# Another order of work in the attention units, a halved first block and SyncE padding in the scatter stage

**Trace summary.** How to read it: one execution, slowest core, us unless ns; L and a number is a source line. 1 busy time by engine, 2 the same in 40 slices (tenths; PEclk the granted TensorE clock), 3 DMA queues, 4 the chain that set the end, 5 groups by cost and what they waited for, 6 DMA issues and landing times.

```text
span 1929.1 us, 34416 instructions
## 1 busy us (share of the span) xinstructions
PE 1687.0 (87%) x10133; PEld 938.3 (49%) x10133; DVE 1462.9 (76%) x4709; ACT 1045.6 (54%) x2307; POOL 894.5 (46%) x886
## 2 busy tenths in 40 slices
PE   4434299999999989989999999999999998998797
PEld 3434156666675644444444444444444444443266
DVE  5655133333345699999999999999999998999766
ACT  1110033333333367767777777777777776776552
POOL 2766600000023056666666566566566566565300
PEclk9555599999999999999999999999999998999999
DMA  5766433333235235434434434434434434443389
GB/s 173 268 254 242 143 98 109 107 108 95 88 87 108 76 81 88 73 70 86 82 64 102 82 63 105 78 61 100 82 64 100 81 65 92 74 79 73 109 284 350
DMA packets 191740, 218.91 MB, mean 113 GB/s; under 512 B 60568, under 2 KB 154011, under 8 KB 189517
## 3 DMA queue, kind: packets, MB, share of 16 engines
q1 hardware_dynamic: 178892, 182.68, 40.2%
q0 software_dynamic: 12672, 34.10, 5.4%
HBM read 95.70 MB, written 76.69 MB: 89 GB/s over the span
## 4 chain that ended last, share of the span: by engine, by line
PE 61%; DVE 15%; DMA 5%; SPq 3%; issue 2%; ACT 2%; DVEq 0%
PE c_ps L1012 11%; PE c_ps L930 11%; PE c_ps L951 10%; PE c_ps L964 9%; PE c_ps L912 6%; DVE c_ps L1181 6%; PE c_ps L1030 6%; DVE c_ps L1151 4%; DMA at_qst<-c_mpart 3%; PE c_ps L1080 2%; SPq L762 2%; PE c_ps L920 2%; PE c_ps L1004 1%; PE c_ps L1022 1%; ACT at_prob L1293 1%
## 5 line engine op out<-in xcount | busy, mean ns | idle before, releaser
L1293 ACT ACTIVATE at_prob<-c_ps 128x512 f32<-128x512 f32 (+2 forms) x1248 | 655.2, 568 | 284.9 <-DVE c_ps L1181 255.3
L1181 DVE TENSOR_TENSOR c_ps<-c_ps,att_bias 128x240 f32<-128x240 f32 (+2 forms) x896 | 376.4, 439 | 43.9 <-PE c_ps L951 43.9
L1151 DVE CUSTOM_DVE_ANT_1 c_ps<-c_ps,att_biasT 128x512 f32<-128x512 f32 x600 | 404.0, 700 | 0.5 <-PE c_ps L930 0.5
L951 PE MATMUL c_ps<-at_qst,at_kst 99*128 99x512 bf16 (+3 forms) x1152 | 323.2, 335 | 48.0 <-DMA at_qst<-c_mpart 41.8
L964 PE MATMUL c_ps<-at_prob,c_vst 128*32 128x512 f32 (+3 forms) x3072 | 321.2, 497 | 4.8 <-ACT at_prob L1293 3.0
L930 PE MATMUL c_ps<-at_kst,at_qst 96*128 96x512 bf16 (+3 forms) x1152 | 308.2, 330 | 1.8 <-ACT c_rest L1276 0.8
L1012 PE MATMUL c_ps<-ffn_wgu,ffn_xT 128*128 x544 | 258.7, 598 | 3.2 <-ACT ffn_xT L1334 2.6
L1400 POOL TENSOR_TENSOR c_ra<-c_qkf,att_cos 128x512 f32<-128x512 f32 x64 | 81.5, 1274 | 377.3 <-ACT c_qkf L1267 377.1
L1207 DVE SCALAR_TENSOR_TENSOR ffn_th<-ffn_th,c_ps 128x256 f32<-128x256 f32 x136 | 57.3, 421 | 254.8 <-ACT ffn_th L1340 254.8
L1156 DVE TENSOR_REDUCE c_mp<-c_ps 128x1 f32<-128x512 f32 (+3 forms) x352 | 222.4, 632 | 0.0
L951 PEld LDWEIGHTS c_ps<-at_qst,at_kst 99*128 99x128 bf16 x1152 | 99.4, 98 | 240.7 <-ACT at_prob L1293 85.5
(11 more groups left out here) (146 smaller groups left out, 2444.6 us busy)
## 6 DMA issues: line engine op xcount, KB each, us to landing
at_qst<-c_part SPq DMA_DIRECT2D x144, 128.0 KB, 3.9
at_kst<-c_part SPq DMA_DIRECT2D x144, 128.0 KB, 4.9
ffn_x<-queue_x SPq DMA_DIRECT2D x136, 128.0 KB, 2.0
tiles_y<-ffn_y SPq DMA_DIRECT2D x136, 128.0 KB, 1.7
at_xb<-in_x SPq DMA_DIRECT2D x8, 1024.0 KB, 6.2
xT<-a_xT SPq DMA_DIRECT2D x8, 1024.0 KB, 11.9
att_xT<-xT SPq DMA_DIRECT2D x8, 1024.0 KB, 5.5
gate<-at_z SPq DMA_DIRECT2D x32, 256.0 KB
```

The source lines that it names most:

```text
L951: ins = M.matmul(st_ps[:, at:at + e - c], kst[j][0:KROWS + MROWS, h, kt * P:(kt + 1) * P], qst[j][0:KROWS + MROWS, h, kt * P + c:kt * P + ...
L1151: ins = V.tensor_tensor_reduce(out=scores, in0=scores, in1=table, scale=1.0, scalar=LOWEST, op0=ALU.add, op1=ALU.max, accum_out=out[:, h, ...
L1181: V.tensor_tensor(near, near, bias[:, j * G + h:j * G + h + per, 0:w], ALU.add).then_inc(biased, 1)
L1293: nc.scalar.activation(prob[:, at:at + per, c:e], bank(u, "piece", q)[:, 0:per * (e - c)].rearrange("p (h k) -> p h k", h=per), ACT.Exp).t ...
```

**Starting point.**

| what | us |
|---|---|
| time, median of 3 | 1932.14 (1930.03 to 1934.01) |
| the profiled execution, its time | 1930.91 |
| its span in the profile | 1929.1 |
| TensorE busy | 1687.0 (87%) |
| VectorE busy | 1462.9 (76%) |
| ScalarE busy | 1045.6 (54%) |
| GpSimd busy | 894.5 (46%) |

**Task.**

```python
xn = _layernorm(x)                        # x: 8 x 1024 x 256
s = attention(xn)                         # 16 heads of 16, rotary, causal, bias by distance, softmax, Wo
logits = h @ router_weight.T              # h = xn as 8192 tokens, 8 experts
top_v, top_i = jax.lax.top_k(softmax(logits), 2)
final = sum over e of w[:, e] * (silu(gate_e(h)) * up_e(h)) @ down_e
x = x + s * silu(final)
```

**Patch.** In `phase_c` only two lists change: the order of the maximum items and `UNIT`. The transpose `T` goes from the 37th piece to the 33rd, the last `m` from the 33rd piece to the 31st, and `N` stands right behind `B`.

```diff
-        MAXI = [max_items()[n] for n in (0, 5, 4, 3, 2, 1, 15, 19, 7, 21, 25, 9, 10, 8, 14, 11, 13, 20, 16, 6, 35, 31, 17, 29, 12, 23, 22, 28, 30, 34, 33, 27, 32, 24, 36, 26, 18, 37)]
+        MAXI = [max_items()[n] for n in (0, 29, 15, 20, 11, 1, 10, 7, 35, 36, 25, 2, 9, 4, 28, 13, 32, 12, 30, 3, 19, 34, 27, 18, 23, 24, 14, 5, 33, 31, 22, 8, 6, 26, 21, 16, 17, 37)]
-        UNIT = ('mmmL s sm sm sB sm s sm s '
-                'sNmmt smm svm smt sm smmv spmm smx '
-                'sm sm sv smm smv sp sm smmxm '
-                'sm smv smvg sm smmxm sm svm sv '
-                'sm s s sv sTx s svv ')
+        UNIT = ('mmmL sm s sm sBN sm s s sm '
+                'smm s smm s smvmmtmm sv smmm sxm '
+                'smv s s smmmv sm s s spm '
+                'smvtm smvm smp smmx smm smvm sgm sv '
+                'sxT s sv s sx s svv ')
```

```diff
-QCAP = B * S
+QCAP = B * S + P
+        BLOCKS = [(0, 0, T // 2), (0, T // 2, T // 2)] + [(b, 0, T) for b in range(1, B)]
...
-            load(0, 0)
-            load(1, 1)
+            load(0)
...
+            load(1)
...
+            for k in range(NBLK):
+                if k + 2 < NBLK:
+                    sp.wait_ge(xn_ready, TILE0[k + 1])
+                    load(k + 2)
+                store(k)
+                if k >= 1:
+                    for_later(k - 1)
+            sp.wait_ge(pad_ready, 1)
+            for e in range(E):
+                row = nc.sync.value_load(padi[0:1, e:e + 1], min_val=0, max_val=DUMMY - P)
+                sp.dma_start(xs[bass.ds(row, P), :], zero[:]).then_inc(pad_done, 16)
...
-            pool.wait_ge(zero_ready, 1)
-            pool.wait_ge(pad_ready, 1)
-            for e in range(E):
-                nc.gpsimd.indirect_dma_start(
-                    xs[:, :], bass.IndirectOffsetOnAxis(ap=padi[:, e:e + 1], axis=0),
-                    zero[:], None, bounds_check=NROW - 1, oob_is_err=False).then_inc(pad_done, 16)
```

More of the change, by code:

```diff
@@ L114, in phase_a @@
         cnti = sb("cnti", [P, E], I32)
-        pcol = sb("pcol", [P, 1])
         padend = sb("padend", [P, E])
         padf = sb("padf", [P, E])
-        padg = sb("padg", [P, E])
-        padi = sb("padi", [P, E], U32)
+        padi = sb("padi", [1, E], I32)
         tiles = sb("tiles", [1, E])
@@ L150, in phase_a @@
         pad_done = sem("pad_done")
+        lower_ready = sem("lower_ready")
         f_psum = sem("f_psum")
@@ L156, in phase_a, with past_tiles @@
         CST = 16 * 7
[L158 to L166, removed]
+        BLOCKS = [(0, 0, T // 2), (0, T // 2, T // 2)] + [(b, 0, T) for b in range(1, B)]
+        NBLK = len(BLOCKS)
+        TILE0 = [sum(nt for _, _, nt in BLOCKS[:k]) for k in range(NBLK)]
+        def past_tiles(k):
+            return sum(nt for _, _, nt in BLOCKS[k % 2:k:2])
         block = ctx.enter_context(nc.Block())
@@ L171, in _, with load, store @@
         def _(sp):
-            for dst, name in ((wr, "wr"), (ident, "ident"), (lowerf, "lower"),
+            def load(k):
+                b, t0, nt = BLOCKS[k]
+                rows = slice(b * S + t0 * P, b * S + (t0 + nt) * P)
+                sp.dma_start(xb[:, k % 2, 0:nt], x[rows, :].rearrange("(t p) d -> p t d", p=P)
+                             ).then_inc(x_loaded[k % 2], 16)
+            def store(k):
+                b, t0, nt = BLOCKS[k]
+                j = k % 2
+                sp.wait_ge(xT_ready, (TILE0[k] + nt) // 2)
+                sp.dma_start(xT_dram[b, :, :, t0 * P:(t0 + nt) * P], xT[:, j, :, 0:nt * P]).then_inc(xT_stored[j], 16)
+                sp.wait_ge(slot_ready, k + 1)
+                sp.dma_start(slots_dram[b].rearrange("p (c t) -> p c t", c=2)[:, :, t0:t0 + nt],
+                             slot[:, j].rearrange("p (c t) -> p c t", c=2)[:, :, 0:nt]).then_inc(slot_stored[j], 16)
+                sp.dma_start(dl_dram[b, :, t0:t0 + nt], dl[:, j, 0:nt]).then_inc(slot_stored[j], 16)
+            load(0)
+            for dst, name in ((ident, "ident"), (wr, "wr"), (lowerf, "lower"),
                               (rev, "rev"), (eoff, "eoff"), (fone, "fone")):
@@ L200, in for_later @@
             def for_later(blk):
-                sp.dma_start(ffn["wgu"][:, bass.ds(blk, 1)], cst["wgu"][:, bass.ds(blk, 1)]).then_inc(ffn["loaded"], 16)
-                sp.dma_start(ffn["wd"][:, bass.ds(blk, 1)], cst["wd"][:, bass.ds(blk, 1)]).then_inc(ffn["loaded"], 16)
+                sp.dma_start(ffn["wgu"][:, blk:blk + 1], cst["wgu"][:, blk:blk + 1]).then_inc(ffn["loaded"], 16)
+                sp.dma_start(ffn["wd"][:, blk:blk + 1], cst["wd"][:, blk:blk + 1]).then_inc(ffn["loaded"], 16)
                 share = 2 * H // B
-                sp.dma_start(frow_dram[bass.ds(blk * share, share)],
-                             fvec_dram[bass.ds(blk * share, share), :].unsqueeze(1).to_broadcast([share, P, NREL])
+                sp.dma_start(frow_dram[blk * share:(blk + 1) * share],
+                             fvec_dram[blk * share:(blk + 1) * share, :].unsqueeze(1).to_broadcast([share, P, NREL])
                              ).then_inc(f_stored, 16)
             sp.wait_ge(f_stored, 16)
[L210 to L216, removed]
-            for j in range(2):
[L218 to L222, removed]
+            for k in range(NBLK):
[9 more added lines that the diff above has]
+                sp.dma_start(xs[bass.ds(row, P), :], zero[:]).then_inc(pad_done, 16)
+            for j in range(2):
+                sp.wait_ge(xT_stored[j], 16 * ((NBLK + 1 - j) // 2))
+                sp.wait_ge(slot_stored[j], 32 * ((NBLK + 1 - j) // 2))
             sp.wait_ge(f_stored, 16 + 16 * B)
             sp.wait_ge(dummy_done, 16 * E)
+            sp.wait_ge(pad_done, 16 * E)
         @block.gpsimd
@@ L228, in _ @@
             nc.gpsimd.memset(zero[:], 0.0).then_inc(zero_ready, 1)
-            nc.gpsimd.iota(pcol[:], [[0, 1]], channel_multiplier=1,
-                           allow_small_or_imprecise_dtypes=True).then_inc(iota_ready, 1)
             nc.gpsimd.iota(tnum[:], [[1, NX]], channel_multiplier=0,
                            allow_small_or_imprecise_dtypes=True).then_inc(iota_ready, 1)
-            def scatter(blk, j):
-                pool.wait_ge(xn_ready, blk * T + T)
-                pool.wait_ge(slot_ready, blk + 1)
+            for k, (_, _, nt) in enumerate(BLOCKS):
+                pool.wait_ge(xn_ready, TILE0[k] + nt)
+                pool.wait_ge(slot_ready, k + 1)
@@ L237, in scatter @@
                 pool.sem_inc(ppassed, 1)
                 for c in range(2):
-                    for t in range(T):
+                    for t in range(nt):
                         nc.gpsimd.indirect_dma_start(
[L241 to L246, removed]
@@ L248, in _ @@
-            pool.wait_ge(zero_ready, 1)
-            pool.wait_ge(pad_ready, 1)
-            for e in range(E):
-                nc.gpsimd.indirect_dma_start(
-                    xs[:, :], bass.IndirectOffsetOnAxis(ap=padi[:, e:e + 1], axis=0),
-                    zero[:], None, bounds_check=NROW - 1, oob_is_err=False).then_inc(pad_done, 16)
+                            xs[:, :], bass.IndirectOffsetOnAxis(ap=slot[:, k % 2, c * T + t:c * T + t + 1], axis=0),
+                            xn[:, k % 2, t, :], None).then_inc(scattered[k % 2], 16)
@@ L254, in _, with root @@
             for j in range(2):
-                pool.wait_ge(scattered[j], 16 * NT)
-            pool.wait_ge(pad_done, 16 * E)
+                pool.wait_ge(scattered[j], 32 * sum(nt for _, _, nt in BLOCKS[j::2]))
         @block.scalar
         def _(act):
-            def root(blk):
-                act.wait_ge(var_ready, blk + 1)
-                nc.scalar.activation(sd[:], var[:], ACT.Sqrt).then_inc(sd_ready, 1)
+            def root(k):
+                act.wait_ge(var_ready, k + 1)
+                nt = BLOCKS[k][2]
+                nc.scalar.activation(sd[:, 0:nt], var[:, 0:nt], ACT.Sqrt).then_inc(sd_ready, 1)
@@ L264, in _ @@
             root(0)
[L266 to L272, removed]
+            for k, (_, _, nt) in enumerate(BLOCKS):
+                if k >= 2:
+                    act.wait_ge(xT_stored[k % 2], (k // 2) * 16)
+                for c in range(nt // 2):
+                    act.wait_ge(xnT_psum, TILE0[k] // 2 + c + 1)
+                    nc.scalar.copy(xT[:, k % 2, :, c * 256:(c + 1) * 256],
@@ L273, in block_ @@
                                    ps[:, c % 2, :].rearrange("p (k s) -> p k s", k=KD)
                                    ).then_inc(xT_ready, 1)
-                    if c == 2 and not last:
-                        root(blk + 1)
-            pairs(act, block_)
+                    if c == nt // 2 - 2 and k + 1 < NBLK:
+                        root(k + 1)
         @block.vector
@@ L288, in seq @@
                 n[0] += 1
-                v.wait_ge(dve, base[0] + n[0])
+                v.wait_ge(dve, n[0])
                 return ins
-            base = [0]
             seq(V.memset(acum[:], 0.0))
             seq(V.memset(rel[NBUCKET:NBUCKET + 1, :], 1.0))
```

(153 more changed lines are left out.)

**Outcome.** The kernel now needs 4.8% more time.

The changed kernel took 2024.86 us, median of 4 runs (2019.62 to 2033.10), the kernel before 1933.08 us. The ratio is 1.0476 with a 95% interval from 1.0435 to 1.0518: 92 us slower. The prediction was 1898 us with a range of 1880 to 1918 us.

The account below looks back on a forecast made before the run. The prediction took GpSimd's stores to limit the scatter stage and nearly full VectorE (482.32 of 500 us busy) to cap the attention units' gain. Sum: 1932 - 12 - 22 = 1898 us, range 1880 to 1918.

Parts of the forecast that it names:

- The scatter stage: First stage, where GpSimd issues all indirect stores: padding on SyncE and a halved first block were to save 12 us.
- the 10.3 us of padding stores: End of the scatter stage: eight padding stores behind GpSimd's last scatter, 7.9 us busy plus 2.4 us between, would leave.
- The halved first block: Scatter stage: first scatter starts perhaps 9 us earlier than its 33.1 us wait, but little of that was expected to stay.
- TensorE's wait for the maxima's parts at the unit boundaries: Attention units: DMA wait at 29 boundaries, 51.9 us in all, 1.8 us each, expected to go with the earlier transpose.
- 0.7 us a unit, minus 22 us: Attention units: gain expected from the removed wait, under VectorE's limit of 1.25 us a unit and after some starvation.
- The strongest way to slower: Attention units: TensorE stands at the transpose or VectorE at the reciprocal, 1 us more per unit, 1951 us; slower 0.05.

**Why the prediction was wrong.**

Point by point, with what was measured.

**The scatter stage, predicted at minus 12 us: the mechanism held, and the size is within what the runs can tell.** With the scatter stage changed alone, the kernel took 1923.95 us against 1934.90 us, ratio 0.9959 (0.9926 to 0.9993): about 8 us, with an interval from 1 to 14 us. The first expert transpose stands at 231.50 us instead of 240.40 us. With the padding on SyncE, GpSimd ends with its last scatter and the 10.3 us of padding stores are gone. The halved first block was forecast to bring nearly nothing, with two blocks more to route (it is one more: nine instead of eight). It was not run alone; in the whole changed stage the early start was lost again: the first scatter begins at 26.58 instead of 34.55 us, but the second block of 1,024 tokens at 58.68 instead of 56.06 us, and the last scatter is issued at 211.30 instead of 208.21 us.

**The transpose of the maxima moves from piece 37 to 33, so that TensorE's wait for the maxima's parts at the unit boundaries goes: right.** It was 51.9 us in 29 waits and is 0.3 us. In the changed kernel alone this would prove little, as TensorE is held up there by another wait and the parts land 5.3 us after their issue (median) instead of 1.9 us. With the transposes of q and k put back they land after 1.9 us again, and TensorE waits for none.

**What that is worth, predicted at 0.7 us a unit, minus 22 us: wrong.** With the changed order of the maxima but the transposes of q and k and the second splits put back to where they had been (within a piece), the kernel took 1926.12 us, against 1923.95 us for the scatter stage alone; with only the splits left late, 1920.53 us. The ratios to the kernel before, 0.9967 and 0.9914 against 0.9959, have overlapping intervals, so the order by itself shows no gain that these runs can measure. Two units, each from one transpose of the maxima to the next, show what became of the wait: the first in the old order (scatter stage changed alone), the second in the new order with transposes and splits put back. The columns are window, us, then busy us (and instructions) of TensorE, its weight loads, VectorE, ScalarE and GpSimd, granted clock, share of the DMA engines, GB/s.

```profile
1181.30:1217.20 35.90, 34.15 (x243) 16.86 (x242) 34.98 (x115) 26.95 (x57) 23.24 (x24) 1.00 0.43 75
```
```profile
1183.10:1219.80 36.70, 35.35 (x243) 16.47 (x243) 35.00 (x114) 26.61 (x57) 23.14 (x23) 1.00 0.43 73
```

Both are the typical unit of their run (the median is 35.9 and 36.7 us). At the same clock TensorE's idle time fell by only 0.4 us, to 1.35 us, and its busy time for the same 243 matmuls grew by 1.2 us, so that a typical unit became 0.8 us longer and not 0.7 us shorter. That the average is still about the same (37.0 and 37.2 us) goes with the old order's uneven units: its clock was below 1.00 in 10 of 31 units, of up to 39.7 us apart from the first, and below 1.00 in 3 of 31 in the new order. The chain of waits of the new order shows VectorE and ScalarE at the unit's head, from 1004.75 to 1013.31 us, with eight exponentials of ScalarE in two rows of four, and TensorE for nearly all the rest of that unit; in the next unit VectorE stands in it again, from 1055.57 to 1062.23 us. Why TensorE's matmuls take 1.2 us more no run isolates.

**The step that failed: that in the attention units only the maxima, their transpose and the reciprocal had moved.** The prediction walked through the transpose of the maxima, the last maximum and the reciprocal of the sums, and put the other moved letters of the unit at nothing, without a reason. The diff also moved the two transposes of q and k for unit u + 2 (`t`) from pieces 9 and 12 to pieces 13 and 25, and the second splits of their values into bf16 parts (`p`) with them. The late transposes are the main cause of the outcome: with these and the two second splits put back, and all else of the change kept, the kernel went from 2024.86 us to 1926.12 us; with the transposes alone put back, to 1920.53 us and without any wait of TensorE for the parts. In the other direction, moving transposes and splits late in the old order, with the gate's tanh at piece 31 as in the changed kernel, took it from 1923.95 to 2059.01 us; with the tanh left at piece 27, behind the late split that GpSimd makes first, it took 2156.20 us.

The mechanism is read from the traces. The second transpose releases ScalarE's cast, and the cast the first six of the twelve DMAs that carry the parts of q and k; the other six follow the second split, and all twelve go out in one run on SyncE, one every 0.64 us. Their 1.5 MB (12 times 128 KB) must land before the first maximum of the next unit. Starting at piece 25 the run lasted from 1062.50 us to a landing at 1077.6 us, 15 us, and TensorE waited at 30 of the unit boundaries, 76.4 us in all. In the view of the transfers from 1060 to 1080 us, in 40 slices of 0.5 us, the DMA engines are busy 8 or 9 tenths from the fifth transfer's time to the end:

```profile
DMA  0000000358999989999999999999999999500100
GB/s 0 0 16 0 0 0 0 115 197 180 160 127 135 115 82 131 127 119 107 131 107 131 127 131 102 127 119 115 131 131 131 108 104 225 182 25 0 33 0 0
```

So the run was held up by the transfers themselves, at 100 to 130 GB/s for most of it, and not only by SyncE's issue; that sending half of them earlier was enough fits this. The Trainium skill, in "DMA: Bandwidth & Descriptors", section "Rules for kernel authors", says to issue a DMA early, compute, and wait for its semaphore late. The trace agrees: with the same twelve transfers and the same order of maxima, six issued 12 us ahead took the wait from 76.4 us to none.

On top of the wait came TensorE's clock. After 2.4 us without work it was granted 0.64 of full speed over the next 4.8 us, and 0.50 (the lower of its two levels, 1.2 GHz) over 4.6 us at another boundary, where a 512-column matmul took 0.43 us in the chain instead of 0.22 us. But the drop does not follow every time: the unit from 1109.8 to 1148.4 us has a wait of 2.5 us for the parts too and a clock of 1.00, and it took 38.6 us, where one at 0.92 took 40.7 us. Against the 36.7 us of a typical unit with transposes and splits put back, that is an estimate of 1.9 us for the wait and 2.1 us for the clock. No run holds the clock still, so the split rests on two of 31 units of one trace. The Trainium skill, in "TensorE: Matmul & The Clock Gate", section "HAM oscillation — how this bites in real kernels", describes a kernel whose wait for a DMA lets the clock fall anew in every turn of its loop. The trace agrees in the main, with a clock below 1.00 in 29 of 31 units, and differs in the other two.

**The strongest way to slower that the prediction named, starvation by the early transpose of the maxima or the early reciprocal, 1951 us: not what happened.** The changed kernel has VectorE's wait at the reciprocal (30.6 us in 28 waits), but with transposes and splits put back and the reciprocal (`N`) at the same early place it is 4.3 us in 2 waits, so that wait came with the late transposes.

**What to carry to other kernels.**

When the order of a software pipeline changes, write down for each step that moved who needs its result and when, not only for the step that the change is about; here the transposes of q and k that feed the next-but-one unit had moved by up to 13 pieces. A chain through a cast, a queue of DMAs and a landing is a deadline: it costs nothing until it is missed, and then a whole wait plus what the idle engine's clock takes. And removing a wait is not yet a gain: 51.9 us of waits went, but in a typical unit TensorE's idle time fell by only 0.4 us, its busy time grew by 1.2 us, and the average unit took about the same time.

**What the runs showed of the hardware that was not expected.**

Twelve DMAs from on-chip memory to on-chip memory, 128 KB each, kept the DMA engines 9 tenths busy for about 12 us at 100 to 130 GB/s for most of it; in one run of twelve a late one took 8.0 us to land, and at most 5.9 us where six were sent ahead. An idle stretch of 2.4 us of TensorE at a unit boundary was followed by a granted clock of 0.64, one of 4.4 us with 1.87 us of work in it by 0.50; in the kernel before, 1.8 us with 0.37 us of work were followed by 1.00. These do not make a rule by length: after a wait of 2.5 us in another unit of the changed kernel the clock stayed at 1.00.
